# Two queues at the head, the first V projection in full fp32 around Q, and the end's row steps on two engines: a decoder layer on eight cores

**Profile.** The page is one execution under the profiler, slowest core; times in us unless marked ns, Lnnn a source line. Parts: engine busy times, 40 slices in busy tenths (PEclk is TensorE's granted clock), DMA queues, the critical chain, the costliest instruction groups (busy, mean ns, idle before and its releaser), DMA issues.

```text
span 231.6 us, 4305 instructions; the slowest of 8 cores (230.2 to 231.6 us)
## 1 busy us (share of the span) xinstructions
PE 222.7 (96%) x1662; PEld 204.9 (88%) x1662; DVE 164.1 (71%) x344; ACT 142.1 (61%) x265; POOL 19.0 (8%) x16
## 2 busy tenths in 40 slices
PE   7999899999999999999999999999999999999980
PEld 3899799999999999999999999999998699988550
DVE  1269795958768595959586675949496587778744
ACT  3188795866767675858576667758585703563310
POOL 0000000041221404040100000000000100000300
PEclk9999999999999999999999999999999999999998
DMA  6999999769687969998787858586846252000001
GB/s 149 287 325 322 338 328 333 183 226 245 209 267 213 304 186 298 281 341 243 275 216 257 204 219 209 180 243 158 233 136 184 91 181 93 1 3 1 0 0 45
DMA packets 13700, 46.36 MB, mean 200 GB/s; under 512 B 1776, under 2 KB 2416, under 8 KB 13552
## 3 DMA queue, kind: packets, MB, share of 16 engines
q1 hardware_dynamic: 13392, 45.89, 65.2%
q10 hardware_dynamic: 288, 0.20, 0.3%
HBM read 45.82 MB, written 0.26 MB: 199 GB/s over the span
## 4 chain that ended last, share of the span: by engine, by line
PE 85%; DMA 5%; issue 5%; DVE 1%; POOL 1%; ACT 1%; POOLq 0%; DVEq 0%
PE bank L842 64%; PE bank L850 7%; DMA raw<-w_stream 5%; PE bank L856 3%; PE bank L1041 3%; PE bank L946 3%; PE bank L894 1%; PE bank L881 1%; PE bank L1071 1%; PE bank L983 1%; POOL raw L388 1%; ACT w_hi L397 0%; DVE raw L655 0%; PE bank L888 0%; POOLq L110 0%
## 5 line engine op out<-in xcount | busy, mean ns | idle before, releaser
L563 DVE TENSOR_TENSOR w_lo<-raw,w_hi 128x1024 fp32r<-128x1024 f32 (+1 forms) x69 | 82.4, 1213 | 6.2 <-ACT w_hi L397 4.7
L842 PE MATMUL bank<-w_hi,xt 128*128 128x256 f32 (+1 forms) x408 | 80.3, 287 | 1.0 <-ACT v L416 1.0
L397 ACT CAST w_hi<-raw 128x1024 fp32r<-128x1024 f32 (+1 forms) x69 | 70.6, 1050 | 4.6 <-DMA raw<-w_stream 4.5
L842 PEld LDWEIGHTS bank<-w_hi,xt 128*128 128x128 f32 x408 | 65.1, 189 | 1.6 <-issue 1.1
L842 PE MATMUL bank<-w_lo,xt 128*128 128x256 f32 (+1 forms) x204 | 57.7, 283 | 0.0
L842 PE MATMUL bank<-xt,w_hi 128*128 128x256 f32 x240 | 44.7, 284 | 0.0
L842 PEld LDWEIGHTS bank<-xt,w_hi 128*128 128x128 f32 x240 | 37.5, 188 | 1.3
L842 PEld LDWEIGHTS bank<-w_lo,xt 128*128 128x128 f32 x204 | 38.5, 189 | 0.2
L842 PE MATMUL bank<-xt,w_lo 128*128 128x256 f32 x120 | 33.6, 280 | 0.0
L592 DVE TENSOR_TENSOR at<-bank,at 128x256 fp32r<-128x256 f32 x15 | 6.4, 424 | 35.5 <-ACT at L424 35.5
L403 ACT ACTIVATE prob<-bank,small 128x256 f32<-128x256 f32 x32 | 14.9, 472 | 13.0 <-DVE small L573 13.0
(11 more groups left out here) (134 smaller groups left out, 274.7 us busy)
## 6 DMA issues: line engine op xcount, KB each, us to landing
raw<-w_stream SPq DMA_DIRECT2D x70, 512.0 KB, 7.0
raw<-ctx_cols SPq DMA_DIRECT2D x6, 512.0 KB, 7.6
raw<-ctx_rows SPq DMA_DIRECT2D x6, 512.0 KB, 5.7
rows<-ffn_rows SPq DMA_DIRECT2D x1, 1152.0 KB, 10.8
first<-first_in SPq DMA_DIRECT2D x4, 256.0 KB, 4.6
raw<-ctx_rows SPq DMA_DIRECT2D x1, 256.0 KB, 3.4
raw<-ctx_cols SPq DMA_DIRECT2D x1, 132.0 KB, 8.7
mask<-mask_in SPq DMA_DIRECT2D x1, 128.0 KB, 11.6
```

What stands on the lines that cost most here:

```text
L397: nc.scalar.copy(parts(k)[0], raw_of(k)).then_inc(hi_done["act"], 1)
L563: nc.vector.tensor_tensor(lo, raw_of(k), hi.bitcast(F32), ALU.subtract).then_inc(lo_done["dve"], 1)
L842: ins = nc.tensor.matmul(out_, lhs(a, st), rhs(b, st), start=start and k == 0, stop=stop and k == n - 1)
```

**Timings so far.**

| what | value |
|---|---|
| median of 3 runs | 234.25 us (233.2 to 263.69) |
| the profiled execution's own time | 233.39 us |
| its span, slowest core (5) | 231.6 us |
| spans of the eight cores | 230.2 to 231.6 us |
| TensorE busy | 222.7 us (96%) |
| VectorE, ScalarE, GpSimd busy | 164.1, 142.1, 19.0 us |
| DMA | 46.36 MB, mean 200 GB/s |

**Task.**

```python
def attn(x, wq, wkv, wo):                      # 32 heads of 128; scores, causal mask, softmax
    q, k, v = ...                              # x @ wq, x @ wk, x @ wv, x is [4, 256, 512]
    probs = softmax(where(causal, q @ k.T * 192 ** -0.5, -1e30))
    return (probs @ v).reshape(B, S, H * 128) @ wo

def ffn(x):                                    # after a cast of x to bf16
    qg, sg = dynamic_quant(x, inv_gate); qu, su = dynamic_quant(x, inv_up)
    inter = silu(qg @ w_gate.T * sg * s_wgate) * (qu @ w_up.T * su * s_wup)
    inter = clip(inter, -10, 10).astype(bfloat16)
    qi, si = dynamic_quant(inter, inv_inter)   # xs = inter * inv; s = max|xs| / 127; q = round(xs / s)
    return qi @ w_down.T * si * s_wdown

x = layernorm(x + attn(x)); x = layernorm(x + cross_attn(x, ctx)); x = layernorm(x + ffn(x))
```

**Change tried.** At the head, chunks 1 and 3 and the second weight are issued from ScalarE's queue and the rest from SyncE's; V's weight of pair 0 comes before Q's in the order. V of pair 0 is computed in plain fp32 for both row blocks, one before Q and one after it, so its weight is neither cast nor split, and the transposes of Q now follow both. The first filler run has 9 matmuls in place of 12, and 3 in place of 5 stand among the chunks. At the end, each of the last two LayerNorms subtracts the mean while GpSimd computes the power, and the multiplication by it is shared, half a row each, by VectorE and ScalarE. The intermediate's two transposes go to two banks, with one copy on ScalarE and one on VectorE; the scaling of `x2` moves behind the latter.

```diff
-    by_turn = [[("q", 0), ("v", 0)]]
+    by_turn = [[("v", 0), ("q", 0)]]
...
-    return k in (("q", 0), ("xq", 0), ("xq", 1), ("xk", 0), ("xk", 1))
+    return k in (("v", 0), ("q", 0), ("xq", 0), ("xq", 1), ("xk", 0), ("xk", 1))
...
+        qi_bank = [bank[5], bank[1]]
...
-            for c in range(DC):
+            for c in (0, 2):
                 sp.dma_start(first[:, c, :], first_in[c]).then_inc(chunk_in[c], 16)
             for n, k in enumerate(ORDER):
+                if n == 1:
+                    continue
...
-            pool.wait_ge(xb_cast, 1)
+            pool.wait_ge(xb_cast, 2)
...
+            for c in (1, 3):
+                act.dma_start(first[:, c, :], first_in[c]).then_inc(chunk_in[c], 16)
             act.dma_start(ident[:, :], ident_in).then_inc(ident_set, 16)
+            act.dma_start(raw_of(ORDER[1]), source(ORDER[1])).then_inc(landed[1], 16)
...
-            high(("v", 0))
-            q_copy(0)
             for p in range(PAIRS):
...
                     high(mine[0])
+                    q_copy(0)
                     qk_high(p, 0)
                     qk_high(p, 1)
                     high(mine[1])
...
+            act.wait_ge(x2_centred, 1)
+            act.wait_ge(rstd_done, 2)
+            nc.scalar.activation(x_bf[:, D // 2:D], x2[:, D // 2:D], ACT.Identity, scale=rstd).then_inc(xb_cast, 1)
...
-            nc.scalar.activation(qit[:, :, :].rearrange("p c t -> p (c t)"), t_bank[:, 0:2 * P], ACT.Identity,
-                                 bias=neg_magic).then_inc(qi_out, 1)
-            act.wait_ge(y_done, 2)
+            nc.scalar.activation(qit[:, 0, :], qi_bank[0][:, 0:P], ACT.Identity, bias=neg_magic).then_inc(qi_out, 1)
+            act.wait_ge(y_centred, 1)
+            act.wait_ge(rstd_done, 3)
+            nc.scalar.activation(y[:, D // 2:D], y[:, D // 2:D], ACT.Identity, scale=rstd).then_inc(y_scaled, 1)
+            act.wait_ge(y_scaled, 1)
             act.dma_start(out[:, D // 2:D], y[:, D // 2:D]).then_inc(stored, 16)
...
-            low(("v", 0))
             for p in range(PAIRS):
...
-            def moments(n_parts):
+            def centre(rows_):
 
                 ch.settle()
-                nc.vector.bn_aggr(mv, stats[:, 0:6 * n_parts + 3]).then_inc(var_done, 1)
+                nc.vector.bn_aggr(mv, stats[:, 0:15]).then_inc(var_done, 1)
                 norms[0] += 1
-                dve.wait_ge(rstd_done, norms[0])
+                dve.wait_ge(var_done, norms[0])
+                return nc.vector.tensor_scalar(rows_, rows_, mv[:, 0:1], None, ALU.subtract)
...
-            moments(2)
-            scaled(x_bf, x2[:, :]).then_inc(xb_cast, 1)
-            dve.wait_ge(xb_cast, 1)
+            centre(x2[:, :]).then_inc(x2_centred, 1)
+            dve.wait_ge(x2_centred, 1)
+            dve.wait_ge(rstd_done, norms[0])
+            nc.vector.tensor_scalar(x_bf[:, 0:D // 2], x2[:, 0:D // 2], rstd, None, ALU.mult).then_inc(xb_cast, 1)
+            dve.wait_ge(xb_cast, 2)
...
-            ch.step(scaled(x2[:, :], x2[:, :]))
+            dve.wait_ge(qi_mm, 2)
+            nc.vector.tensor_scalar(qit[:, 1, :], qi_bank[1][:, 0:P], -MAGIC, None, ALU.add).then_inc(qi_second, 1)
+            ch.step(nc.vector.tensor_scalar(x2[:, :], x2[:, :], rstd, None, ALU.mult))
...
-            moments(2)
-            for half in HALF_ROW:
-                scaled(y[:, half], y[:, half]).then_inc(y_done, 1)
+            centre(y[:, :]).then_inc(y_centred, 1)
+            dve.wait_ge(y_centred, 1)
+            dve.wait_ge(rstd_done, norms[0])
+            nc.vector.tensor_scalar(y[:, 0:D // 2], y[:, 0:D // 2], rstd, None, ALU.mult).then_inc(y_done, 1)
...
-                    if c == 0:
-                        keep_clock(3)
...
-                    if c in (1, 2):
-                        keep_clock(1)
+                    if c == 1:
+                        keep_clock(3)
+                def first_v(r):
+                    return exact(v0_bank[:, r * S:(r + 1) * S], lambda c: x_f4[:, c, r * P:(r + 1) * P],
+                                 lambda c: v_raw[:, c * S:(c + 1) * S], range(DC))
+
+                pe.wait_ge(*landing(("v", 0)))
+                first_v(0)
                 pe.wait_ge(*landing(("q", 0)))
                 exact(v_bank[:, 0:S], lambda c: x_f4[:, c, P:2 * P], lambda c: q_raw[:, c * S:(c + 1) * S],
                       range(DC)).then_inc(q_mm, 1)
-
-                pe.wait_ge(*landing(("v", 0)))
-                exact(v0_bank[:, 0:S], lambda c: x_f4[:, c, 0:P], lambda c: v_raw[:, c * S:(c + 1) * S], range(DC))
+                first_v(1).then_inc(v_mm, 1)
                 pe.wait_ge(q_out, 1)
                 transpose_q(0)
                 transpose_q(1)
                 pe.wait_ge(x_lo, 2)
-                pe.wait_ge(*low_count(("v", 0)))
-                slot = w_slot(("v", 0))
-                three(v0_bank[:, S:2 * S], lambda a, c: xt4[:, a, c, P:2 * P],
-                      lambda b, c: w_parts[b][:, slot, c * S:(c + 1) * S], range(DC)).then_inc(v_mm, 1)
                 q_project(1)
                 scores(0)
...
-            keep_clock(12)
+            keep_clock(9)
...
-                ins = nc.tensor.transpose(t_bank[:, c * P:(c + 1) * P], in_xs[:, c * P:(c + 1) * P], ident[:, :])
-            ins.then_inc(qi_mm, 1)
+                nc.tensor.transpose(qi_bank[c][:, 0:P], in_xs[:, c * P:(c + 1) * P], ident[:, :]).then_inc(qi_mm, 1)
             keep_clock(2, gate_t_bank[1])
             pe.wait_ge(qi_out, 1)
             for j in range(2):
                 for c in range(2):
+                    if j == 0 and c == 1:
+                        pe.wait_ge(qi_second, 1)
```

More of the change, by code:

```diff
@@ L264, in build @@
         magic_set = sem("magic_set")
+        x2_centred = sem("x2_centred")
+        y_centred = sem("y_centred")
+        y_scaled = sem("y_scaled")
+        qi_second = sem("qi_second")
         xb_cast = sem("xb_cast")
@@ L651, in _ @@
             norms = [0]
-            def scaled(dst, src):
-                return nc.vector.tensor_scalar(dst, src, mv[:, 0:1], rstd, ALU.subtract, ALU.mult)
             def part_stats(j, src):
```

**Effect.** New time over old: 1.0223, so slower.

The changed kernel took 238.41 us (median of 4 runs, 238.08 to 240.16). The kernel before had one more run beside the three above, of 233.04 us, and all four have a median of 233.72 us. The run of 263.69 us was in a slower state of the chip and is left out of the comparison, so the time before is taken as 233.2 us, the median of the other three. The ratio is 1.0223, with a 95% interval of 1.0187 to 1.0259: 5.2 us slower, where 234.4 us was forecast.

A forecast was written before the change was run, and what follows sets the result against it. TensorE was taken to bound the kernel to about 213 us, then one chain of row steps. 234.25 + 0.7 (head) - 0.35 (end) = 234.6, less a little for the median: 234.4 us, range 233.0 to 235.8.

The forecast's parts named there:

- the one on the queues: Head: two queues can bring the weights earlier, but the transfers share one bandwidth; no time was put on it.
- The clock was a rival: Head: second weight lands some 3 us late, TensorE idles and slows, kernel ends near 239.5 us; chance of slower 0.03.
- The second and third links: Head, after a late second weight: TensorE idles, then falls back to the slow spacing of its first fillers.
- The fillers' term: Head: three fillers less at the start save 0.6 us at most, two less among the chunks some 0.4 us.
- V's added block: Head: V's second rows in plain fp32 put 1.66 us before Q's transposes, which start 0.6 to 0.9 us later.
- the wait behind it: Head, after Q's transposes: a 3.6 us chain doesn't shrink, leaving about 1 us idle ahead of K of pair 1.
- the sum at K of pair 1: Head: K of pair 1 starts at 18.7 to 19.0 us, before 18.14, so the head loses about 0.7 us.
- The end: Last norms and store: two copies give about 0.2 us, the last store's issue comes about 0.2 earlier; in all 0.35 us.
- The starting value: Whole kernel: 234.25 us, to which the head's loss was added and from which the end's gain was taken.

**Why the prediction was wrong.**

**The main cause is the identity's place in ScalarE's queue, behind two 256 KB chunks.** The change moved two of the first four chunks of input from SyncE's queue to ScalarE's, ahead of the identity, a 64 KB constant. TensorE needs the identity for the first residual, right behind its matmuls on the first two chunks. Before, it was issued at 0.75 us, ahead of everything on that queue, and was never waited for. In the changed kernel it was issued at 1.67 us and landed 8.0 to 9.1 us later, and TensorE waited for it in every core, 0.7 to 3.8 us. With the identity's issue moved back to the front of that queue, and nothing else, the kernel took 235.67 us in place of 238.41: 2.7 of the 5.2 us. With the two chunks on ScalarE's queue as the only change to the kernel before, it took 237.16 us against 233.49.

**The step that failed is the one on the queues.** The prediction gave them no price: they could bring the weights earlier, but shared one bandwidth. The second half was right, and its consequence was missed. If all transfers share the engines, a second queue adds no speed, and what it changes is the order. A 64 KB transfer that had an empty queue to itself then lands after half a megabyte on its own queue. It is that place that counts: with the identity at the front again it landed 3.0 to 3.9 us after its issue, though the other queue carried the same transfers. The changed kernel with its queues put back took 234.18 us, a ratio of 1.0037 to before, against 1.0223 with them. So the queues cost 4.2 us (1.9%), and all the rest 0.9 us. The Trainium skill ("DMA: Bandwidth & Descriptors", "Issuing engines are not separate DMA queues") says that transfers issued by different engines run on the same 16 DMA engines and interleave, and that issuing from several only saves the issue time. The traces agree: with two chunks on ScalarE's queue SyncE's began to issue the weights at 1.65 in place of 2.58 us, and the kernel was no faster for it.

**Part of the queues' cost is not the identity.** With it in front, a chunk was waited for instead, 0.3 to 2.1 us over the cores, which no core did before and one did, for 0.2 us, with one queue. That kernel was 1.5 us slower than the one with a single queue. ScalarE's first cast, which waits for the second chunk, started at 7.24 us on average with two queues and the identity first, and at 5.02 us with one queue. A likely reading is that SyncE's weights compete with the two chunks on the other queue, where in one queue they came after them. It fits the waits; no run separated it from the identity's own place ahead of the chunk.

**The clock was a rival, with another transfer as its cause.** The prediction's way to a clear slowdown was a late second weight, idle time and TensorE's slow spacing, with an end near 239.5 us. The second and third links came true, the first was the identity. After TensorE had stood still for it, the granted clock fell to 0.50 in three of the eight cores. The stretch from the residual to the matmuls on the raw weights took 4.9 us there and 3.3 us in the others. The kernel's time is that of the slowest core, so these 1.6 us count: the three cores had the longest spans, 235.4 to 236.5 us, where the others had 234.2 to 234.8. The prediction gave this way 3% and named only the weights for it. That its 239.5 us lie near the measured 238.41 is in part luck: the transfer that came late was another one. No transfer's landing was checked against TensorE's order, and the identity's was at hand: 2.8 to 3.9 us from issue to landing before, with an empty queue to itself.

**The fillers' term was too large.** Three fillers less at the start and two less among the chunks were to give about 1.0 us. In the changed kernel with its queues put back, the matmuls on the raw weights began 0.42 us earlier on average than before the change (10.36 for 10.78 us). The start was 0.64 us earlier, but in three of the eight cores the first two chunks then fell into the slow start that fillers had covered: in one of them eight loads took 2.88 us where they took 0.84 and 0.84 before. Behind the residual, 0.4 us more were lost: three fillers stood there in place of two, and three cores waited 0.2 to 0.3 us for a transfer.

**V's added block and the wait behind it were read rightly, and the sum at K of pair 1 came out by luck.** 1.66 us more in front of the transposes was the forecast for V's second rows in plain fp32; with the queues put back the stretch from the first raw weight to the transposes grew from 3.43 to 5.21 us, small waits for a weight included. The chain behind the transposes, copies, cast and remainder, did not shrink: 3.71 us where 3.6 was forecast, with 1.0 us idle ahead of K of pair 1 in every core of the changed kernel. With the K weight cast and split ahead of those copies that stretch fell to 2.6 us, and later stages kept the gain. The forecast had the transposes 0.6 to 0.9 us later and the whole head 0.7 us later. With the queues put back the transposes came 1.36 us later (15.57 for 14.21 us), since the fillers gave less, and K of pair 1 0.74 us later (19.26 for 18.52 us), since in most cores that stretch had taken longer before, 4.31 us on average, than the 3.76 us of the one core that the forecast read.

**The end was read rightly.** 0.35 us were forecast; the stretch from the last cross-attention step to the last store's issue fell from 16.37 to 16.00 us, within 0.02 us in every core. In the kernel's time it can't be seen: with the end's changes alone the ratio was 0.9998, from 0.9972 to 1.0025.

**The starting value was too high.** The forecast added its terms to 234.25 us, and 233.2 us is the time that the changed kernel is compared with. As a difference, head and end were to cost 0.35 us together; without the queues they cost 0.9 us (0.5 to 1.2).

**What to carry to other kernels.**

When loads move to another queue, list for each transfer what stands ahead of it there and when its reader needs it, the small constants above all: 64 KB cost 2.7 us here because the first instruction that reads them stands early in TensorE's order. A piece of work dropped from one engine helps only if what hangs on the same event moves too; here V's cast was gone, but the next weight's cast still stood behind the copies that wait for the transposes. Read a stretch in every core before it goes into a sum: 3.76 us in one core was 4.31 us on average. And fillers at a start aren't all waste: what replaces them can run at their slow pace.

**What the runs showed of the hardware.**

- A 64 KB transfer took 2.8 to 4.1 us from issue to landing with nothing before it on its queue, and 7.7 to 9.4 us behind two of 256 KB, with the other queue busy as well.
- A wait of TensorE did not always bring the lower clock. In the changed kernel waits for the identity of 2.1, 2.5 and 3.8 us were followed by it and waits of 2.8, 3.1 and 3.3 us in other cores were not. With only the two chunks moved to ScalarE's queue, waits of 2.0 to 2.9 us were and waits of 1.2 to 1.4 us were not. Where it fell, the stretch behind took 1.6 to 1.7 us longer.
- The granted clock in the profile reads 1.00 from the first microsecond, also where fillers are 0.43 us apart and loads take 337 ns for 190. The slow start is seen in the spacing alone.
